# Moving the second normalisation, its turn and the gate of half the batches from an attention loop into the expert rounds behind it

## The chip, the core and the metric

The kernel runs on one core of a Trainium2 chip. The metric is the time of one execution on the device in microseconds (us), as the median of several runs. Below, a row of the profile is taken from one further execution, recorded by the hardware profiler. PE is TensorE's matmul, PEld its weight load, DVE is VectorE, ACT is ScalarE, POOL is GpSimd, and SP is the sync engine whose queue issues most of the DMAs. All of them run their own instruction lists and meet at semaphores.

## The reference

For x of 64 batches × 128 tokens × 128 features and a context of 64 × 120 × 128:

```
x = x + cross_attention(layernorm(x), ctx, ctx, bias)      # 16 heads of 64, scale 128**-0.5, bias 128 x 120
z = layernorm(x)
affinity = softmax(z @ gate_w.T)                           # over 8 experts, then transposed to experts x tokens
gating, idx = top_k(affinity, 32)                          # each expert takes 32 of a batch's 128 tokens
for each expert: h = silu(z[idx] @ w_gate.T) * (z[idx] @ w_up.T);  y = h @ w_down.T     # inner width 512
x = x + scatter_add(idx, gating * y)
```

All arrays are float32. The layernorms have no weights.

## The kernel before

Float32 products of TensorE are made of float16 ones: each operand is split into a high and a low float16 part, and three products (high×high, high×low, low×high), called thirds, are summed. The splitting costs a cast (ACT or POOL makes the high part) and a subtraction (POOL or DVE makes the low part).

**Attention, `attention()`.** One slot t works on one batch in four groups of four heads; the stages of one batch are spread over several slots, so that each slot holds pieces of several batches. Slots 5 to 62 run as a hardware loop with two slots in its body, those ahead and behind are unrolled (the ones behind, 63 to 67, drain the pipeline). In every slot SP issues, in this order, a DMA transpose of one group's float16 parts of the softmax weights and outputs (line 276), the load of a context, a second transpose, the load of a slice of the experts' weights, two transposes, and the load of x; each transpose waits until DVE (line 596) and POOL (line 333) have written the parts.

The second layernorm of batch b and its gate run in the same slots: DVE takes the statistics of the residual sum in slot b+3 (line 576), aggregates them in slot b+4 (line 535, for two batches in one: b and the one whose first layernorm is due), POOL forms (variance + eps) to the power −0.5 (lines 345 and 353, on two columns), DVE normalises (line 583), ACT and POOL split the result into `xg_hi` and `xg_lo` (lines 477 and 386), PE turns the float32 result (line 746), ACT copies the turned batch into SBUF (line 463), PE multiplies it by the gate's 8 columns in float32 (line 755), and ACT copies the logits (line 466).

**Routing, class `Routing`.** For 32 batches at a time: the maximum over the experts and the difference to it (`shift`, DVE), the exponent (ACT), sums and quotients (`shares`, DVE), a turn on PE, the copy of the turned affinities (`fetch`), four `take`s (each the 8 largest of every row, their indices, and their replacement by a low value), the gains, a regrouping on PE, and the tokens' numbers (`tokens`). The instance "first" serves batches 0 to 31 and stands in the last attention slots. The instance "later" serves batches 32 to 63: its shift, exponent and shares stand right ahead of the experts, its takes in the first steps of the experts.

**Experts, `experts()`.** Four rounds of 16 batches, 8 steps (one expert each) in a round. In a step PE makes four quarters of `projections` (gate and up products for 128 of the 512 inner features, 24 matmuls of 512 columns in a quarter), `down` of the step before behind quarter 2, and pieces of `gather` (the next round's tokens by products with one-hot rows) and `scatter` (the last round's results back to their tokens). ACT applies silu (line 1174), splits off the high parts of the hidden values (line 1181) and of the outputs (line 1187), and copies gathered tokens (line 1164). DVE multiplies gate and up (line 1269), weighs the outputs (line 1277) and makes one-hot rows (line 1253); POOL makes the low parts (lines 1225 and 1231). SP's order in a step is: a store of the results of the round before (line 1017), in even steps the DMA transpose of one-hot rows for the next round (`turn`, line 1026), then four DMAs that move an expert's outputs (`move`, line 1009), which wait for POOL's low part of these outputs. In round 0 all steps are unrolled; in rounds 1 to 3 steps 2 to 7 form a loop.

Of the kernel before, what the change touches and what calls it, by code (L numbers as in the profile page):

```python
# [13 lines left out]
WSCALE = 16.0  # L14
FRONT = 5
# [7 lines left out]
def cross_attention_moe_kernel(nc, x, ctx_t, bias, wqkv_t, wp_t, gate_t, ffn_w, out):  # L23
# [22 lines left out]
    with ExitStack() as ctx:  # L46
# [26 lines left out]

        attention(nc, locals())
# [3 lines left out]
def attention(nc, v):  # L78
# [7 lines left out]
    x_in0, pick, regroup, CAP = (v[n] for n in ("x_in0", "pick", "regroup", "CAP"))  # L86

    with ExitStack() as ctx:
# [84 lines left out]
        proj_written, x1_ready = sem("proj_written"), sem("x1_ready")  # L173
        regroup_ready, pick_padded = sem("regroup_ready"), sem("pick_padded")
# [19 lines left out]

        def live(b):

            return not isinstance(b, int) or 0 <= b < B
# [13 lines left out]
        def slots(eng, slot, end=last, loop_end=loop_end, first=first):  # L211
# [88 lines left out]
        def _(pool):  # L300
            pool.memset(ident[:, :], 0.0).then_inc(pool_chain, 1)
            pool.memset(half[:, :], -0.5).then_inc(const_ready, 1)
# [33 lines left out]
            def slot(t, par):  # L336
# [4 lines left out]
                pool.wait_ge(stats_ready, t + 2)  # L341
                if some(t + 1):
                    pool.wait_ge(rstd_ready, t + 1)
                alone(pool)
                pool.tensor_scalar(vpe[:, :], mv[:, :, 1], EPS, None, ALU.add).then_inc(vpe_ready, 1)
                pool.wait_ge(vpe_ready, t + 2)
                alone(pool)
                if some(upto(t + 1)):
                    pool.wait_ge(xn_ready, upto(t + 1))
                if some(t - 4):  # L350
                    pool.wait_ge(xn2_ready, t - 4)
                alone(pool)
                pool.tensor_tensor(rstd[:, :], vpe[:, :], half[:, :], ALU.pow).then_inc(rstd_ready, 1)
# [28 lines left out]
                if live(t - 4):  # L382
# [27 lines left out]
        def _(act):  # L410
# [10 lines left out]
            def step(t, par, g):  # L421
# [3 lines left out]
                if isinstance(t, int) and t == 0 and g == 0:  # L425
# [3 lines left out]
                                         scale=WSCALE).then_inc(wp_hi_ready, 1)  # L429
                if live(tw):  # L430
# [19 lines left out]
                if gw == 2:  # L450
                    if live(tw - 4):
                        act.wait_ge(x2T_written, tw - 3)
# [7 lines left out]
                    if live(tw - 4):  # L460
# [3 lines left out]
                if gw == GROUPS - 1 and live(tw - 4):  # L464
# [8 lines left out]
                if g == 2 and live(t - 4):  # L473
# [24 lines left out]
        def _(dve):  # L498
            dve.wait_ge(const_ready, 7)

            def step(t, par, g):
# [22 lines left out]
                if g == 0:  # L524
                    if live(t + 1):
                        dve.wait_ge(x_stats_ready, t + 2)
                    if live(t - 4):
# [6 lines left out]
                    for k in [k for k, b in ((0, t + 1), (1, t - 4)) if live(b)]:  # L534
# [841 lines left out]
```

## Time and profile before

| what | value |
|---|---|
| time, median of 3 runs (lowest to highest) | 1020.72 us (1020.68 to 1021.39) |
| the profiled execution's own time | 1020.3 us |
| its span (first to last instruction) | 1018.2 us |
| busy PE, PEld | 967.5 us (95%), 797.6 us (78%) |
| busy DVE, ACT, POOL | 875.7 us (86%), 835.6 us (82%), 736.8 us (72%) |

A busy time is the sum of an engine's instructions; what an engine waits inside the span is the rest. The shares are means over two very different stretches, the attention (up to about 722 us) and the experts (the remainder), so a stretch has to be read by itself. The profile's page also divides the chain of work that ended last by engine; rows of a view are named "engine, line, operation, output<-inputs, shape".

### The profile page before, as it was taken

Reading aid. Unit: us, or ns where it says so; the run is one execution under the profiler, and the core shown is the slowest. Engines: PE = TensorE matmul, PEld = TensorE weight load, DVE = VectorE, ACT = ScalarE, POOL = GpSimd, SP = SyncE. Lnnn points to the kernel's source line nnn. Section 1 sums busy time; section 2 is a strip of 40 time slices with the busy share of each in tenths; the row PEclk is TensorE's granted clock in tenths of the full one; section 3 lists DMA queues with packets and bytes.
Section 4 is the critical chain, followed back from the end, with each engine's and each line's share of the span. In section 5 each row is a group of like instructions: output and inputs, shape, how many; then the busy total and the mean of one; then the engine's idle time right before and its main releaser. Section 6 shows DMA issues by size and latency. Waiting matters only on the chain. (4 is left out here: it accounts for less than half of the span.)

```text
span 1018.2 us, 46564 instructions
## 1 busy us (share of the span) xinstructions
PE 967.5 (95%) x13512; PEld 797.6 (78%) x13512; DVE 875.7 (86%) x3910; ACT 835.6 (82%) x2521; POOL 736.8 (72%) x1156
## 2 busy tenths in 40 slices
PE   4999999999999999999999999996899999999995
PEld 3788888988898888888888889985466666666764
DVE  5999999999999999999999999998866565655553
ACT  5889999999999999999999999983677677677561
POOL 7777777777777777777777777765477677677673
PEclk9999999999999999999999999996999999999998
DMA  3999998998988988998889989887412232231212
GB/s 113 170 160 175 172 175 162 173 174 168 172 168 171 171 169 169 170 172 169 172 170 171 172 170 174 170 152 122 57 43 53 55 71 49 55 73 32 63 41 73
DMA packets 457488, 135.21 MB, mean 133 GB/s; under 512 B 434400, under 2 KB 450784, under 8 KB 457440
## 3 DMA queue, kind: packets, MB, share of 16 engines
q1 hardware_dynamic: 456576, 132.44, 68.5%
q10 hardware_dynamic: 864, 2.16, 0.6%
q8 instruction: 26, 0.43, 0.2%
q14 instruction: 22, 0.18, 0.1%
HBM read 16.58 MB, written 4.19 MB: 20 GB/s over the span
## 5 line engine op out<-in xcount | busy, mean ns | idle before, releaser
L484 ACT ACTIVATE probs<-neg,negmax 128x120 f32<-128x120 f32 x1024 | 320.3, 387 | 48.8 <-DVE negmax L519 48.2
L519 DVE CUSTOM_DVE_ANT_0 neg<-bk_s,bias_sb 128x120 f32<-128x120 f32 x1024 | 226.3, 274 | 4.4 <-PE bk_s L675 2.6
L325 POOL CAST parts<-probs 128x480 f16<-128x480 f32 x256 | 152.3, 595 | 99.0 <-ACT probs L484 99.0
L333 POOL TENSOR_TENSOR parts<-o_sb,parts 128x256 f16<-128x256 f32 x256 | 171.9, 671 | 47.5 <-ACT parts L449 47.2
L1225 POOL TENSOR_TENSOR hid<-hid_f,hid 128x512 f16<-128x512 f32 x128 | 168.8, 1324 | 44.6 <-ACT hid L1181 44.1
L675 PE MATMUL bk_s<-qk 64*128 64x120 f32 x2048 | 181.4, 295 | 6.2 <-DVE negmax L519 3.2
L596 DVE TENSOR_TENSOR parts<-probs,parts 128x480 f16<-128x480 f32 x256 | 171.9, 671 | 0.0
L1269 DVE TENSOR_TENSOR hid_f<-bk_u,silu 128x512 f32<-128x512 f32 x128 | 88.2, 690 | 85.2 <-POOL hid L1225 40.0
L675 PEld LDWEIGHTS bk_s<-qk 64*128 64x128 f32 x2048 | 135.0, 186 | 28.1 <-issue 6.7
L441 ACT COPY qk<-bk_a 128x496 f32<-128x496 f32 x256 | 146.2, 571 | 1.9 <-PE bk_a L662 1.9
L718 PE MATMUL bk_o<-v_hi,w_f 120*128 120x65 f16 x1024 | 121.5, 196 | 3.6 <-DVE o_sb L569 2.4
L720 PE MATMUL bk_o<-v_hi,w_f 120*128 120x65 f16 x1024 | 121.0, 194 | 0.0
L719 PE MATMUL bk_o<-v_lo,w_f 120*128 120x64 f16 x1024 | 120.5, 192 | 0.0
L660 PE MATMUL bk_a<-xT,x_in 128*128 128x128 f16 x512 | 113.2, 221 | 2.9 <-ACT qk L441 2.5
L449 ACT CAST parts<-o_sb 128x256 f16<-128x256 f32 x256 | 105.7, 413 | 8.7 <-DVE o_sb L569 8.7
L1181 ACT CAST hid<-hid_f 128x512 f16<-128x512 f32 x128 | 79.3, 620 | 40.7 <-DVE hid_f L1269 39.8
L662 PE MATMUL bk_a<-xT,x_in 128*128 128x128 f16 x512 | 112.1, 219 | 0.0
L661 PE MATMUL bk_a<-xT,x_in 128*128 128x128 f16 x512 | 112.0, 219 | 0.0
L661 PE MATMUL bk_a<-ctx_hi,x_in 128*128 128x120 f16 x512 | 110.8, 216 | 0.0
L662 PE MATMUL bk_a<-ctx_lo,x_in 128*128 128x120 f16 x512 | 110.8, 216 | 0.0
L660 PE MATMUL bk_a<-ctx_hi,x_in 128*128 128x120 f16 x512 | 110.7, 216 | 0.0
L702 PE MATMUL bk_y<-wp_hi,w_f 128*128 128x128 f16 x512 | 101.3, 223 | 9.8 <-DMA w_f<-parts 8.9
(178 smaller groups left out, 3448.6 us busy)
## 6 DMA issues: line engine op xcount, KB each, us to landing
y_all<-y SPq DMA_DIRECT2D x128, 64.0 KB, 2.0
wst<-ffn_w SPq DMA_DIRECT2D x64, 96.0 KB, 2.8
w_f<-parts SPq DMA_TRANSPOSE x264, 3.7
x_sb<-x SPq DMA_DIRECT2D x64, 64.0 KB, 2.5
out<-x_sb SPq DMA_DIRECT2D x16, 256.0 KB, 2.2
ctx_f<-ctx_t SPq DMA_DIRECT2D x64, 60.0 KB, 2.6
w_f<-wqkv_t ACTq DMA_DIRECT2D x3, 512.0 KB, 5.5
x_in<-wp_t ACTq DMA_DIRECT2D x1, 512.0 KB, 6.3
```

What stands on the lines that cost most here:

```text
L325: pool.tensor_copy(p_parts[g][:, 0, :, 0:K], probs[g % 2][:, :, :]).then_inc(p_hi_ready, 1)
L333: pool.tensor_tensor(o_parts[g5][:, 1, :, :], o_sb[g5 % 2][:, :, :], o_parts[g5][:, 0, :, :], ALU.subtract).then_inc(o_lo_ready, 1)
L441: nc.scalar.copy(qk[pw][:, gw, :], bk_a[:, 0:QK]).then_inc(qk_ready, 1)
L484: e = nc.scalar.activation(probs[g % 2][:, i, :], neg[g % 2][:, i, :], ACT.Exp, bias=negmax[g % 2][:, i:i + 1], scale=-1.0)
L519: r = nc.vector.tensor_tensor_reduce(out=neg[g % 2][:, i, :], in0=bk_s[i % 2][:, (i // 2) * K:(i // 2 + 1) * K], in1=bias_sb[:, :], scale= ...
L596: nc.vector.tensor_tensor(p_parts[g1][:, 1, :, 0:K], probs[g1 % 2][:, :, :], p_parts[g1][:, 0, :, 0:K], ALU.subtract).then_inc(p_lo_ready, 1)
L660: nc.tensor.matmul(out, lh, rh, start=True, stop=False)
L661: nc.tensor.matmul(out, ll, rh, start=False, stop=False)
L662: return nc.tensor.matmul(out, lh, rl, start=False, stop=True)
L675: m = nc.tensor.matmul(bk_s[h][:, j * K:(j + 1) * K], qk[p1][r, g, j * S:(j + 1) * S], qk[p1][r, g, GP * S + j * K:GP * S + (j + 1) * K], ...
L718: nc.tensor.matmul(bk_o[:, i * OW:(i + 1) * OW], ph, v_hi[p2][0:K, h, :], start=True, stop=False)
L1225: nc.gpsimd.tensor_tensor(hid[1][par][:, ic, :], hid_f[ic % 2][:, :], hid[0][par][:, ic, :], ALU.subtract).then_inc(hid_lo_ready, 1)
```

## The change

Batches 32 to 63 leave the second layernorm and the gate of the attention slots (`live2`): there these run for batches 0 to 31 alone, in slots up to 36. The loop of slots is split in two at slot 35, with slots 35 and 36 unrolled between them. For batches 32 to 47 the same work stands in expert round 0, for 48 to 63 in round 1 (16 batches in each), and round 1 is unrolled as round 0 is. There the statistics are taken in step 0, the aggregates, the power (one instruction on 16 columns) and the first normalised four batches in step 1, the other twelve batches up to step 3; ACT and POOL split four batches at a time (512 columns); SP turns the float16 parts by two DMA transposes of 8 batches each in steps 2 and 3; PE multiplies them in steps 3 and 4 by float16 parts of the gate's weights, which were multiplied by 256; DVE adds the two sums of each batch's logits. The routing of each 16 batches follows in steps 5 to 7 of the same round, with the exponent on ACT between two silus. The routing in the stretch ahead of round 0 and the takes in steps 0 to 4 of round 0 are gone.

```diff
+        def live2(b):
+            return 0 <= b < NORM2_SLOTS if isinstance(b, int) else in_norm2[0]
...
-            with eng.Fori(FRONT, loop_end - 1, 2) as t:
+            in_norm2[0] = True
+            with eng.Fori(FRONT, norm2_end - 1, 2) as t:
+                slot(t, FRONT % 2)
+                slot(t + 1, (FRONT + 1) % 2)
+            for t in range(norm2_end, norm2_end + 2):
+                slot(t, t % 2)
+            in_norm2[0] = False
+            with eng.Fori(norm2_end + 2, loop_end - 1, 2) as t:
...
+                if live(t + 1) or live2(t - 4):
...
-                if live(t - 4):
+                if live2(t - 4):
...
-                if isinstance(r, int) and r == 0:
+                if isinstance(r, int) and r < 2:
                     for e in range(2, E):
                         step(r, e, e % 2, gather, False)
...
-        route = Routing(nc, v, "later", y_flat[:, E * M * D:].bitcast(F32), AHEAD, R, bk_c, bk_c)
+        routes = [Routing(nc, v, f"later{p}", route_scratch[:, :], p + 2, p + 3, bk_aff, bk_idx, route_wide) for p in range(2)]
...
+            def turn_normed(p, pair):
+                sp.wait_ge(lower2_ready, 4 * p + 2 * pair + 2)
+                alone(sp)
+                if p + pair:
+                    sp.wait_ge(gate2_written, 2 * p + pair)
+                    alone(sp)
+                b = 16 * (p + 2) + 8 * pair
+                for i, half in ((0, xg_hi), (1, xg_lo)):
+                    sp.dma_start_transpose(x2T[:, i, :, :], half[:, b:b + 8, :].rearrange("p a b -> p (a b)")
+                                           ).then_inc(x2T_moved, 16)
...
                     if e % 2 == 0 and r1 < R:
                         turn(r1, m)
+                    if r < 2 and e in (2, 3):
+                        turn_normed(r, e - 2)
                     move(r, e)
...
+            def gate_logits(p, pair):
+                pe.wait_ge(x2T_moved, 32 * (2 * p + pair + 1))
+                for k in range(8):
+                    at = bk_logits[:, 2 * E * (8 * pair + k):2 * E * (8 * pair + k + 1)]
+                    nc.tensor.matmul(at, x2T[:, 0, k, :], gate_parts[:, 0, :, :].rearrange("p a b -> p (a b)"),
+                                     start=True, stop=False)
+                    t = nc.tensor.matmul(at, x2T[:, 1, k, :], gate_parts[:, 1, :, :].rearrange("p a b -> p (a b)"),
+                                         start=False, stop=True)
+                t.then_inc(gate2_written, 1)
...
                 projections(r, e, n, 0)
+                if r < 2 and isinstance(e, int) and e == 7:
+                    routes[r].regrouped(pe)
...
                 projections(r, e, n, 2)
-                if isinstance(n, int) and n == 0:
-                    route.turn(pe)
-                if isinstance(n, int) and n == TOKENS_STEP:
-                    route.regrouped(pe)
+                if r < 2 and isinstance(e, int) and e in (3, 4):
+                    gate_logits(r, e - 3)
...
                 projections(r, e, n, 3)
+                if r < 2 and isinstance(e, int) and e == 5:
+                    routes[r].turn(pe)
...
+            def upper2(p, q):
+                b = 16 * (p + 2) + 4 * q
+                act.wait_ge(xn2b_ready, 4 * p + q + 1)
+                nc.scalar.copy(xg_hi[:, b:b + 4, :], xn2[:, q % 2, :, :]).then_inc(upper2_ready, 1)
...
                 gate(n, 0)
                 if with_gather and odd:
                     x_in_part(r + 1, m, 1)
+                if prep and e in (2, 3):
+                    upper2(r, 2 * (e - 2))
                 gate(n, 1)
+                if prep and e == 5:
+                    routes[r].exponent(act, 1.0 / GSCALE)
                 hid_hi(n, 0, odd)
...
                 gate(n, 3)
+                if prep and e in (2, 3):
+                    upper2(r, 2 * (e - 2) + 1)
                 if not first:
                     y_hi(n - 1)
...
-            route.exponent(act)
...
+                if prep and e == 1:
+                    deviation(r)
                 for ic in range(IC - 1):
                     hid_lo(n, ic, odd)
+                    if prep and e in (2, 3) and ic == 0:
+                        lower2(r, 2 * (e - 2))
                 if not first:
                     y_lo(n - 1)
+                if prep and e in (2, 3):
+                    lower2(r, 2 * (e - 2) + 1)
+            def deviation(p):
...
+                nc.gpsimd.tensor_tensor(rstd2, vpe2, half2[:, :], ALU.pow).then_inc(rstd2_ready, 1)
+            def lower2(p, q):
+                b = 16 * (p + 2) + 4 * q
+                pool.wait_ge(upper2_ready, 4 * p + q + 1)
+                nc.gpsimd.tensor_tensor(xg_lo[:, b:b + 4, :], xn2[:, q % 2, :, :], xg_hi[:, b:b + 4, :],
+                                        ALU.subtract).then_inc(lower2_ready, 1)
...
+            def prepare(p, e, ic):
+                route = routes[p]
+                if e == 0 and ic in (1, 3):
+                    stats_of(p, ic // 2)
+                if (e, ic) == (1, 0):
+                    aggregate(p)
+                if (e, ic) in ((1, 3), (2, 1), (2, 3), (3, 1)):
+                    normed(p, (4 * (e - 1) + ic - 2) // 2)
+                if (e, ic) == (5, 0):
+                    gate_sum(p)
+                    route.shift(dve)
+                if (e, ic) == (5, 2):
+                    route.shares(dve)
+                if (e, ic) == (6, 0):
+                    route.fetch(dve)
+                if e == 6:
+                    for what in range(3):
+                        route.take(dve, ic, what)
+                if (e, ic) == (6, 3):
+                    route.gains(dve)
+                if (e, ic) == (7, 0):
+                    route.tokens(dve)
...
                 hidden(n, 0)
+                if prep:
+                    prepare(r, e, 0)
```

`stats_of` issues 8 statistics, `aggregate` 16 aggregates, `normed` 4 normalisations of 128×128, `gate_sum` one reduction of 256 columns to 128. `prepare(r, e, ic)` stands behind each of the four `hidden(n, ic)` of DVE's step.

## Rows read from the trace of the kernel before

**Rows 1.** Windows: stretch, length, busy (instructions) of PE, PEld, DVE, ACT, POOL; clock, DMA share, GB/s.

```profile
100.00:648.00 548.00, 541.80 (x8783) 489.38 (x8780) 546.02 (x2911) 514.58 (x1716) 416.36 (x780) 1.00 0.90 171
663.00:722.00 59.00, 45.45 (x582) 37.44 (x580) 54.81 (x246) 36.23 (x124) 30.83 (x52) 0.80 0.75 131
...
740.00:789.00 49.00, 49.00 (x454) 31.83 (x453) 32.05 (x57) 35.99 (x78) 38.80 (x30) 1.00 0.23 50
```

**Rows 2.** Waits of SP's queue, 100 to 400 and 648 to 722 us: total, times, longest.

```profile
SPq L209 <- DVE parts L596: 1.7, 8, 0.3
...
SPq L209 <- DVE parts L596: 12.9, 12, 2.6
```

**Rows 3.** Timeline of SP's queue, one slot: first issue and the same of the next.

```profile
469.80 1.43 SPq L276 DMA_TRANSPOSE w_f<-parts  x1
...
480.26 1.44 SPq L276 DMA_TRANSPOSE w_f<-parts  x1
```

**Rows 4.** Lines of DVE by form, 400 to 610 us: busy, mean ns, idle before.

```profile
L583 DVE TENSOR_SCALAR xn<-x_sb,mv,rstd 128x128 f32 x20 | 7.1, 355 | 0.0
...
L576 DVE BATCH_NORM_STATS2 stats<-x_sb 128x6 f32 x20 | 5.6, 279 | 0.0
L535 DVE BATCH_NORM_AGGREGATE mv<-stats 128x2 f32<-128x6 f32 x40 | 4.8, 160 | 0.0
```

**Rows 5.** Waits of DVE, 663 to 722 us.

```profile
DVE xn L583 <- POOL rstd L353: 1.1, 1, 1.1
```

**Rows 6.** Timeline of ACT at the experts' start: start, length, operation, idle before.

```profile
723.19 0.42 ACT L836 ACTIVATE y_all<-y_all 128x256 f32<-128x256 f32 x1 [1.60 <-DVE y_all L828]
723.62 1.28 ACT L1215 ACT_TABLE_LOAD   x1
724.91 0.20 ACT L1215 ACTIVATE y_f<-gain 128x1 f32<-128x1 f32 x1
```

**Rows 7.** Timeline of all engines, step 3 of round 0.

```profile
746.75 0.38 PE L1068 MATMUL bk_g<-x_in,ffn_hi 128*128 128x512 f16 x1
...
746.79 0.61 ACT L1187 CAST y<-y_f 128x512 f16<-128x512 f32 x1
...
747.48 1.16 POOL L1231 TENSOR_TENSOR y<-y_f,y 128x512 f16<-128x512 f32 x1 [0.61 <-ACT y L1187]
...
748.71 2.41 SPq L1009 DMA_DIRECT2D y_all<-y  x4
...
751.16 0.22 PE L1082 MATMUL bk_y<-ffn_hi,hid 128*128 128x128 f16 x1
751.21 0.22 PE L1083 MATMUL bk_y<-ffn_hi,hid 128*128 128x128 f16 x1
751.25 1.25 SPq L1026 DMA_TRANSPOSE hot<-hot_t  x1
```

**Rows 8.** The one-hot tile `hot`, transposed by DMA: from issue to landing.

```profile
DMA to landing us min/median/max: 3.1/3.1/4.8
```

**Rows 9.** Timeline, step 5 of round 0 and the start of step 6.

```profile
766.49 0.68 DVE L1269 TENSOR_TENSOR hid_f<-bk_u,silu 128x512 f32<-128x512 f32 x1
...
772.20 0.38 PE L1068 MATMUL bk_g<-x_in,ffn_hi 128*128 128x512 f16 x1
```

**Rows 10.** Lines of DVE, 740 to 1000 us: a one-hot and the maxima of a take.

```profile
L1253 DVE TENSOR_TENSOR back<-iota,pick 128x1024 f32 (+1 forms) x16 | 24.5, 1532 | 0.0
...
L875 DVE MAX8 y_all<-y_all 128x8 f32<-128x128 f32 x4 | 1.0, 278 | 0.0
```

**Rows 11.** Lines of POOL by form, 400 to 610 us: the power and the add.

```profile
L353 POOL TENSOR_TENSOR rstd<-vpe,half 128x2 f32<-128x2 f32 x20 | 21.2, 1061 | 5.2 <-POOL vpe L345 5.2
...
L345 POOL TENSOR_SCALAR vpe<-mv 128x2 f32<-128x2 f32 x20 | 4.4, 220 | 0.2
```

**Rows 12.** Windows at the end of the kernel, columns as in rows 1.

```profile
1004.40:1007.80 3.40, 0.55 (x10) 0.38 (x7) 0.69 (x1) 0.62 (x1) 1.15 (x1) 1.00 0.01 1
1011.20:1014.60 3.40, 3.13 (x30) 3.13 (x31) 1.73 (x3) 0.00 (x0) 0.00 (x0) 0.50 0.13 51
```

More of the change, by code:

```diff
@@ L571, in step @@
                                             ALU.mult).then_inc(o_ready, 1)
-                if g == X1_GROUP and live(t - 3):
+                if g == X1_GROUP and live2(t - 3):
                     dve.wait_ge(x1_ready, t - 2)
@@ L786, with __init__ @@
 class Routing:
-    def __init__(self, nc, v, name, scratch, first, end, bk_aff, bk_idx):
+    def __init__(self, nc, v, name, scratch, first, end, bk_aff, bk_idx, wide=None):
         self.nc, self.first, self.end, self.n = nc, first, end, end - first
@@ L1192, in step @@
                 first = isinstance(n, int) and n == 0
+                prep = r < 2 and isinstance(e, int)
                 if not first:
@@ L1295, in add, with stats_of, aggregate @@
                     in1=at, op0=ALU.mult, op1=ALU.add).then_inc(out_ready, 1)
+            def stats_of(p, half):
+                for k in range(8 * half, 8 * half + 8):
+                    a = nc.vector.bn_stats(stats2[:, k, :], x_sb[:, 16 * (p + 2) + k, :])
+                a.then_inc(stats2_ready, 1)
+            def aggregate(p):
+                dve.wait_ge(stats2_ready, 2 * (p + 1))
+                if p:
+                    dve.wait_ge(rstd2_ready, p)
+                for k in range(16):
+                    a = nc.vector.bn_aggr(mv2[:, k, :], stats2[:, k, :])
+                a.then_inc(mv2_ready, 1)
@@ new lines, in normed @@
+            def normed(p, q):
+                dve.wait_ge(rstd2_ready, p + 1)
+                if 4 * p + q > 1:
+                    dve.wait_ge(lower2_ready, 4 * p + q - 1)
+                for k in range(4):
+                    a = nc.vector.tensor_scalar(xn2[:, q % 2, k, :], x_sb[:, 16 * (p + 2) + 4 * q + k, :],
+                                                mv2[:, 4 * q + k, 0:1], rstd2[:, 4 * q + k:4 * q + k + 1],
+                                                ALU.subtract, ALU.mult)
+                a.then_inc(xn2b_ready, 1)
@@ L1324, in step @@
                 hidden(n, 3)
-                if early:
-                    route.take(dve, n, 2)
-                if isinstance(n, int) and n == TOKENS_STEP:
-                    route.tokens(dve)
-                    nc.vector.nop().then_inc(pick_ready, 1)
+                if prep:
+                    prepare(r, e, 3)
                 if with_scatter:
@@ L1332, in step @@
                         add(r - 1, m, bk_q[m])
-            route.shift(dve)
             hot_rows(M)
-            route.shares(dve)
             rounds(dve, step)
```

123 lines of the change are left out of this document (78 added, 45 removed).

## The prediction

> **What bounds the kernel now.** I read the windows first [rows 1]. The attention loop (100 to 648 us) has DVE busy 546.02 of 548.00 us and PE 541.80, so both look like the limit. Then the waits of SP's queue: from 100 to 400 us it waited 1.7 us in 8 waits [rows 2]. Its list of issues for one slot runs from the transpose at 469.80 to the same place at 480.26 us with only issuing in between [rows 3]: 10.46 us, and the loop's mean slot is 10.53. So SP, which issues 4 transposes and 3 loads in every slot, is a third limit, and it is full where DVE is. In the last slots, 648 to 722 us, SP waits 12.9 us for DVE [rows 2]; there DVE is the bound alone (54.81 of 59.00 us, PE 45.45) [rows 1]. In the expert rounds PE is busy 49.00 of 49.00 us and DVE 32.05 [rows 1]: an instruction that makes PE wait is paid in full, one on DVE, ACT or POOL only if PE comes to wait for it.
>
> **Removed from the loop.** Batches 32 to 63 lose on DVE one normalise, one statistics and one of two aggregates: 0.355 + 0.279 + 0.160 = 0.79 us a slot [rows 4]; PE loses a transpose and a gate product, ACT two copies and a cast, POOL a subtraction. In slots 36 to 59 SP still issues the same seven, so I take its 10.46 us against the slot's 10.53 as what is left: 0.06 a slot, 24 slots, **−1.4** (bounds: 0, and 24 × 0.79 = 19 if SP can be hurried). From slot 60 on DVE is the bound: 5 slots × 0.79 = 4.0, and the drain's wait of DVE for the deviation, 1.1 [rows 5], goes too: **−5.1** (3 to 6). At the experts' start the later routing's exponent leaves the space ahead of the table load at 723.62; ACT had stood 1.60 us before it for DVE's shift [rows 6]: **−1.3** (0.6 to 2.8). Round 1 unrolled and the loop split in two: I take **−0.5** (0 to 0.7). Gains: 8.3.
>
> **Added to rounds 0 and 1, four stalls of PE.** The path is normed (DVE), upper2 (ACT), lower2 (POOL), two transposes (SP), 32 gate products (PE, ahead of down). The first three have some steps' room, SP has not. In step 3 of round 0 PE comes to the first instruction of down at 751.16. SP's order puts the new transposes behind the move of expert 1 (748.71 to 751.12, for it waits for POOL's 1.16 us, which waits for ACT's cast at 746.79) and behind the turn of the one-hot rows (751.25, 1.25 us) [rows 7]. The new cast ahead of that ACT cast (128×512, 0.61 as the cast itself) moves the row 0.6 later. So the two new transposes go out at about 752.6 and 753.9. They have the size of the turn (8 blocks), which lands 3.1 us after its issue [rows 8], so the later lands at 757.0 and, with the 0.6, at 757.6: 6.5 us after PE was there. In step 4 the second pair stands behind the move of expert 2, which follows down of expert 2, the very next thing PE does after the first stall. Three steps take 25.45 us (746.75 [rows 7] to 772.20 [rows 9]), 8.4 each; so in the trace the move that starts at 748.71 follows a down that began one step before 751.16, at 742.8, by 5.9 us (DVE, ACT and POOL in turn). From the first stall's end it is 5.9 to the move, 2.4 for its issues, 1.3 for the first transpose's issue, 3.1 for the second to land, 0.6 for the new cast and 0.5 for the products and gaps: 13.8. PE is back at the same place after 8.4: 5.4. In round 1 a store goes ahead, one issue more, as one of the move's four (2.41 / 4 = 0.6 [rows 7]): 7.1 and 6.0. Sum **+25.0** (22 to 28).
> The products themselves, 64 with 16 columns each: two matmuls of 128 columns start 0.05 us apart [rows 7], so at most 3.2, and it may be less: **+2** (0 to 3.2).
>
> **The clock after the stalls.** After PE's idle 3.4 us at the end (busy 0.55 of 1004.40 to 1007.80) the granted clock is 0.50 in the window 1011.20 to 1014.60, with PE busy 3.13 of 3.40 [rows 12]: the 1.2 GHz level. The drain, 663 to 722 us with PE busy 45.45 of 59.00, has a mean of 0.80 [rows 1]. So I expect each of the four stalls to be followed by half clock, at a loss between half of one such window of 3.40 us (1.7) and all of it (3.4): 2.2 each, **+8.8** (0 to 14).
> The Trainium skill (TensorE: Matmul & The Clock Gate, the section on HAM oscillation) says that groups of matmuls parted by waits for DMA fall to half clock each time, which rows 12 show for one gap. By it the 8.8 stays in the sum for all four stalls; if no stall here did it, the sum would be 1052.
>
> **The routing of rounds 2 and 3, inside the steps.** *Step 5:* the exponent stands in ACT's order between the second gate and the cast of the first hidden, so each of its two table switches (1.28 us each, [rows 6]) is in the chain hidden, sum and shift (three DVE operations, 1.2), load 1.28, exponent 0.3, cast and the gather's copies 1.3, load 1.28, silu 0.6, hidden 0.68, shares 1.0. Counted from the hidden that starts at 766.49 [rows 9] these 8.3 end at 774.8; PE wants the shares after projections 3, where the next step would start, 772.20 [rows 9]: 2.6 late. I take 0.8 off, because that hidden can start earlier when the old takes and tokens no longer stand before it: 1.8 a round, **+3.6** (2 to 5).
> *Step 6:* DVE now has the fetch (0.3), four takes (three passes of 0.28 each [rows 10], two in the last, with value loads and gaps some 1.1 each, 4.0 in all), four hiddens (2.7), a one-hot (1.53 [rows 10]), gated 0.69, gains 0.4: 9.6 us from 2.6 us into the step, so its indices stand at 12.2; PE, at regrouped one set of 24 matmuls into step 7, is there at 9.4: 2.8, less 0.2 for overlap, **+5.2** for two rounds (3 to 7).
> *The power on 16 columns.* On 2 columns it takes 1.061 us, the add beside it 0.220 [rows 11]. If most of it is a fixed cost, 16 columns take about 1.1; if it goes per column, (1.061 − 0.220) × 8 = 6.7. I take 3, between them; POOL stands in the chain of hiddens (38.80 busy of 49.00 us [rows 1], its parts nearly without room), so what is over 1 us reaches PE: 2 a round, **+4** (0 to 11.4).
> Statistics (16 × 0.28 = 4.5), aggregates (16 × 0.16 = 2.6) and normalise (16 × 0.355 = 5.7) per round lie on DVE in steps 0 to 3, which is idle 17 of 49 us there [rows 1]: nothing; without that cover, 12.8 a round. Taken away in round 0 are the old takes of steps 0 to 4, also under PE: nothing.
>
> **Sum.** 25.0 + 2 + 8.8 + 3.6 + 5.2 + 4 = 48.6 lost, 1.4 + 5.1 + 1.3 + 0.5 = 8.3 gained: +40.3. The span was 1018.2, and the profiled execution with the 2.1 us around it 1020.3: 1020.3 + 40.3 = 1060.6. The median of the runs stands 0.4 above that execution: **1061**.
>
> **Rivals.**
> *The clock holds and the power is a fixed cost* (for: it is one gap only that rows 12 show, and stalls here lie between full steps): 1061 − 8.8 − 4 = 1048.
> *DVE was the loop's bound and SP merely kept up* (for: DVE 99.6% busy; an SP that is never early would also show no waits; against: 10.46 us of issues without a pause): the loop gives 19 for 1.4, 1061 − 17.6 = 1043.
> *The power goes per column* (for: nothing in the rows parts a fixed cost from one per column): 11.4 for 4, 1068.
> *Each table switch costs more than its load row*, because ACT is drained around it (against: at 723.62 load and next operation stand 1.29 apart [rows 6]): four switches, at as much again as the load, 1.3 each: 5.2, 1066.
> The Trainium skill (ScalarE: Activation LUTs, What ACT_TABLE_LOAD costs) gives 1.28 us for the load, as rows 6, and 1.38 more for the drain, which rows 6 do not show.
> *The other side: the tokens' way is short enough.* If SP sends the new transposes 6.5 us earlier than I say, they land before PE is there; then stalls, their clock, and with them most of the routing's lateness fall away: 1061 − 25.0 − 8.8 − 3.6 − 5.2 − 4 = 1014. It decides at a landing before 751.2 in step 3 of round 0; against it stands SP's order, which rows 7 show in full.
>
> **How the numbers follow.** Forecast 0.47; clock holds 0.20; DVE-bound loop 0.12; power per column 0.08; the drains 0.04; the other side 0.06; the rest, 0.03, above 1078 or within 2 us of no change. The range 8 in 10 goes from 1036 (the DVE-bound loop with some of the clock kept, below 1043) to 1078 (the power per column, 1068, with the clock at its upper 14 and the stalls at 28); the case at 1014 and what lies over 1078 are left out. The forecast's own range is 1053 to 1069. A difference of 0.2%, 2 us, is about what a measurement of this kernel can tell from none. Faster 0.06 is the other side; the same 0.02; slower 0.92, all other cases.
>
> **What would show it.** In the trace after: PE waiting some 6 us for the transposes at gate_logits, four times; the granted clock at 0.50 behind each; five table loads of ACT; PE waiting about 2 us ahead of routes.turn and of regrouped; the power's duration on 16 columns; SP's queue still without waits in slots 37 to 59 and a slot of 10.4 to 10.5 us there. I am wrong if the loop's second half is shorter by 0.5 us a slot or more (SP was no bound), or if the transposes are issued before the move and the turn have gone out.

## The result, and the profile of the changed kernel

The changed kernel takes 1079.59 us (median of 4 runs, 1079.3 to 1080.0), the kernel before 1020.75 us: a ratio of 1.0573 [1.0559, 1.0586], 58.8 us slower. The direction was forecast; the size (1061, range up to 1078) was not. The profiled execution of the changed kernel has a span of 1077.7 us, 59.5 more than before.

The windows of the changed kernel answer to [rows 1]. A row gives the stretch and its length, the busy time of PE, PEld, DVE, ACT and POOL with the number of instructions, the granted clock, the DMA share and the GB/s:

```profile
100.00:390.00 290.00, 287.03 (x4650) 259.09 (x4648) 287.76 (x1542) 271.83 (x909) 219.74 (x414) 1.00 0.91 171
430.00:640.00 210.00, 204.19 (x3299) 178.63 (x3297) 204.17 (x1055) 189.51 (x595) 158.17 (x277) 1.00 0.90 169
740.00:810.00 70.00, 51.91 (x419) 32.20 (x417) 44.51 (x71) 36.41 (x73) 38.36 (x32) 0.85 0.22 43
810.00:880.00 70.00, 53.53 (x476) 34.48 (x476) 48.79 (x95) 38.10 (x81) 42.00 (x36) 0.93 0.27 61
```

The first line is the attention with the second layernorm, the second line without it: DVE and PE are no longer full there (204 of 210 us), and yet no time is gained. In the expert rounds PE, which was busy all the time, stands idle a quarter of 740 to 810 us, and the clock is granted at 0.85.

Two places in SP's queue show the loop's pace. In the waits of SP from 390 to 648 us there is one line, and one slot of the second loop in its timeline is again a list without a pause:

```profile
SPq L222 <- DVE parts L620: 0.3, 1, 0.3
```

```profile
526.26 1.42 SPq L296 DMA_TRANSPOSE w_f<-parts  x1
527.97 0.65 SPq L265 DMA_DIRECT2D ctx_f<-ctx_t  x1
529.00 1.48 SPq L296 DMA_TRANSPOSE w_f<-parts  x1
530.85 0.60 SPq L275 DMA_DIRECT2D wst<-ffn_w  x1
531.84 3.30 SPq L296 DMA_TRANSPOSE w_f<-parts  x2
535.48 0.56 SPq L255 DMA_DIRECT2D x_sb<-x  x1
537.00 1.45 SPq L296 DMA_TRANSPOSE w_f<-parts  x1
```

Between the issues, 0.3 to 0.4 us go to register and semaphore instructions, and 0.96 us ahead of the last issue, where the loop's branch stands. Over slots 39 to 59 a slot takes 10.59 us (before 10.54).

The waits of PE from 722 to 921 us (total, times, longest) say where the expert rounds lost:

```profile
PE bk_c L1170 <- DMA xg_lo<-xg_lo: 20.5, 4, 6.3
PE bk_u L1118 <- DVE hid_f L1369: 6.9, 7, 2.1
PE bk_h L924 <- DVE route_scratch L914: 4.8, 2, 2.4
PE bk_x L1103 <- ACT x_in L1227: 4.3, 4, 2.2
PE bk_h L883 <- DVE logits L872: 2.1, 2, 1.0
PE bk_c L1154 <- DVE x_sb L1393: 1.8, 1, 1.8
```

The first line is the gate products that wait for the transposes (four stalls), the third the regrouping that waits for the takes, the fifth the turn that waits for the shares. The second, fourth and sixth are waits for ordinary work of the rounds that came late.

An account of the 59.5 us, from the start of each expert step's first gate product in the two traces: step 1 of round 0 begins 0.8 us later than before, so the attention with the experts' start gained nothing (forecast −8.3). Steps 1 to 7 of round 0 are 30.9 us longer, round 1 is 27.8 longer, rounds 2 and 3 and the end are as before. In these two rounds PE is idle 40.4 us more than before: 20.5 for the transposes, 13.0 for late ordinary work, 4.8 for indices, 2.1 for shares. That leaves 18.3 us, of which the 64 gate products take 1.7 (0.027 us apart), and 16.6 us remain.

Most of the remainder is half clock. In these rounds the granted clock falls to 0.50, the 1.2 GHz level, in six stretches, in steps 3, 4 and 7 of either round: 757.2 to 770.9, 781.1 to 787.9, 811.8 to 815.3, 863.0 to 869.9, 880.1 to 886.9 and 910.8 to 914.2 us. PE works 30.5 us in them, 1.7 of it at the gate products. At full clock the other 28.8 us would be 14.4, so 14.4 us are lost to the clock: 9.0 behind the four stalls, 3.4 behind the two waits for the indices (2.41 us each), and 1.9 in step 3 of round 0 before its stall. The last 2.2 of the 16.6 us I can assign to nothing. The first and the third stretch, and one without a fall between them, which holds the 1.03 us of waiting for the shares:

```profile
757.20:770.90 13.70, 8.93 (x71) 6.03 (x69) 8.15 (x10) 4.08 (x9) 6.08 (x6) 0.50 0.36 78
788.00:811.00 23.00, 20.04 (x171) 12.06 (x168) 17.49 (x40) 17.08 (x34) 13.25 (x11) 1.00 0.19 36
811.80:815.30 3.50, 3.50 (x12) 1.54 (x11) 3.37 (x6) 1.78 (x5) 1.26 (x2) 0.51 0.30 75
```

By step, in us (before, after):

| step | 1 | 2 | 3 | 4 | 5 | 6 | 7 |
|---|---|---|---|---|---|---|---|
| round 0 | 9.68, 10.40 | 8.08, 12.13 | 8.60, 20.32 | 8.25, 16.91 | 8.60, 9.96 | 8.08, 8.08 | 8.61, 13.02 |
| round 1 | 12.66, 15.11 | 8.08, 8.43 | 8.85, 19.58 | 8.08, 17.03 | 8.85, 9.96 | 8.08, 8.08 | 8.85, 13.01 |

SP's queue and PE in step 3 of round 0, from the timeline, answer to [rows 7]:

```profile
756.59 2.41 SPq L1045 DMA_DIRECT2D y_all<-y  x4
760.04 1.24 SPq L1062 DMA_TRANSPOSE hot<-hot_t  x1
761.38 1.26 SPq L1074 DMA_TRANSPOSE xg_lo<-xg_hi  x1
762.69 1.32 SPq L1074 DMA_TRANSPOSE xg_lo<-xg_lo  x1
```

```profile
765.87 0.20 PE L1170 MATMUL bk_c<-gate_parts,xg_lo 128*128 128x16 f16 x1 [3.79 <-DMA xg_lo<-xg_lo]
...
766.48 0.31 PE L1134 MATMUL bk_y<-ffn_lo,hid 128*128 128x128 f16 x1
766.59 0.31 PE L1132 MATMUL bk_y<-ffn_hi,hid 128*128 128x128 f16 x1
```

The order is the one forecast: move, turn, the two new transposes, landing at 765.8. Behind the stall the products of down stand 0.107 us apart in place of 0.055. Windows around it, 759.5 to 765.8 and 765.8 to 771.4:

```profile
759.50:765.80 6.30, 1.60 (x4) 0.28 (x3) 5.85 (x8) 3.06 (x7) 3.38 (x3) 0.50 0.66 135
765.80:771.40 5.60, 5.53 (x67) 5.51 (x68) 0.05 (x1) 0.20 (x1) 1.16 (x1) 0.55 0.01 3
```

PE was at the products 3.8 us early, not 6.5. Both ends had moved: counted from the start of the step, PE came 9.7 us in (4.4 before), for it had waited 3.2 us in step 3 and run at 0.50 since 757.2; the transposes landed 13.5 us in (forecast 10.9). What made the waits in steps 2 and 3 shows in the lines of DVE (busy, mean ns of one) and POOL, and in the timeline of both in step 3 of round 1:

```profile
L1418 DVE TENSOR_SCALAR xg_hi<-x_sb,route_scratch 128x128 f32<-128x128 f32 x32 | 27.6, 923 | 0.0
```

```profile
L1332 POOL TENSOR_TENSOR route_scratch<-route_scratch,half 128x16 f32<-128x16 f32 x2 | 5.9, 2932 | 0.2
```

```profile
854.39 3.67 DVE L1418 TENSOR_SCALAR xg_hi<-x_sb,route_scratch 128x128 f32<-128x128 f32 x4
854.60 1.16 POOL L1306 TENSOR_TENSOR y<-y_f,y 128x512 f16<-128x512 f32 x1 [0.32 <-ACT y L1250]
855.71 1.16 POOL L1338 TENSOR_TENSOR xg_lo<-xg_hi 128x512 f16<-128x512 f32 x1
856.83 1.16 POOL L1300 TENSOR_TENSOR hid<-hid_f,hid 128x512 f16<-128x512 f32 x1
857.99 1.21 DVE L1353 TENSOR_TENSOR hot_t<-iota,pick 128x1024 f16<-128x1024 f32 x1
```

The normalise, 0.355 us in [rows 4], takes 0.92 on average. The group of four lasts as long as POOL's three instructions beside it; one by one they are 0.33, 1.19, 1.19 and 1.19 us. It is so for all 32: ten take 0.33 us, with POOL idle or only just beginning beside them, and 22 take 1.18 to 1.20, each of which ends 0.08 us behind an instruction of POOL. The power on 16 columns takes 2.93 us (forecast 3).

### The profile page after: what moved, and what is told of

The parts are those of the page before. It is cut to its first block and busy times, and to the rows that moved or that the text cites. A ratio compares the mean times of both kernels' runs of the same rounds, so it can differ in the third digit from the quotient of the medians.

```text
span 1077.7 us, 45504 instructions
## 1 busy us (share of the span) xinstructions
PE 979.6 (91%) x13482; PEld 795.0 (74%) x13482; DVE 904.9 (84%) x3923; ACT 834.4 (77%) x2440; POOL 734.7 (68%) x1128
## 5 line engine op out<-in xcount | busy, mean ns | idle before, releaser
L346 POOL CAST parts<-probs 128x480 f16<-128x480 f32 x256 | 156.8, 612 | 110.7 <-ACT probs L508 110.6
L1300 POOL TENSOR_TENSOR hid<-hid_f,hid 128x512 f16<-128x512 f32 x128 | 161.4, 1267 | 61.4 <-ACT hid L1244 61.2
L620 DVE TENSOR_TENSOR parts<-probs,parts 128x480 f16<-128x480 f32 x256 | 175.7, 686 | 0.0
L729 PE MATMUL bk_y<-wp_hi,w_f 128*128 128x128 f16 x512 | 101.4, 223 | 19.2 <-DMA w_f<-parts 16.1
L1237 ACT ACTIVATE silu<-bk_g 128x512 f32<-128x512 f32 x128 | 76.8, 601 | 46.9 <-PE bk_g L1120 46.2
L688 PE MATMUL bk_a<-ctx_hi,x_in 128*128 128x120 f16 x512 | 111.0, 217 | 0.0
L689 PE MATMUL bk_a<-ctx_lo,x_in 128*128 128x120 f16 x512 | 111.0, 217 | 0.0
```

The costliest lines, as they stand in the source:

```text
L346: pool.tensor_copy(p_parts[g][:, 0, :, 0:K], probs[g % 2][:, :, :]).then_inc(p_hi_ready, 1)
L620: nc.vector.tensor_tensor(p_parts[g1][:, 1, :, 0:K], probs[g1 % 2][:, :, :], p_parts[g1][:, 0, :, 0:K], ALU.subtract).then_inc(p_lo_ready, 1)
L688: nc.tensor.matmul(out, ll, rh, start=False, stop=False)
L689: return nc.tensor.matmul(out, lh, rl, start=False, stop=True)
L1300: nc.gpsimd.tensor_tensor(hid[1][par][:, ic, :], hid_f[ic % 2][:, :], hid[0][par][:, ic, :], ALU.subtract).then_inc(hid_lo_ready, 1)
```

## The experiments

Each kernel was timed beside runs of the kernel before; the ratio is to these. The changed kernel's is 1.0573 [1.0559, 1.0586].

**SP's slots written out, in both kernels.**

```diff
-            slots(sp, slot, end=B + 3, loop_end=loop_end - 2)
+            for t in range(first, B + 3):
+                slot(t, t % 2)
```

> The changed kernel with SP's slots of the attention written out, all constants, in place of its two hardware loops; the other engines keep theirs. Theory (SP's list of issues and register instructions, 10.46 us a slot, bounds the slots without the second normalisation): without the register instructions a slot of SP is about 10.0, so the slots 37 to 59 go from 10.56 to 10.0-10.2 and the kernel from 1079.6 to 1068-1074. Rival (the slot is bound by PE, DVE or the DMA engines, and SP only keeps up): no change, 1078-1081, with SP now waiting some 0.4 us in every slot.

> The same edit in the kernel before, where the second normalisation is in every slot. Theory (DVE, 99.6% busy, is as full as SP there): 1018 to 1021, at most 0.3% faster, SP waiting for DVE. Rival (DVE's busy time holds slack, since its instructions are stretched while SP sets the pace): as much as in the changed kernel or more, 1005-1012.

Measured: the changed kernel 1072.2 us, 1.0488 [1.0466, 1.0510]; the kernel before 1021.86, 0.9994 [0.9984, 1.0005]. Slots 39 to 59 went from 10.59 to 10.20 us in the changed kernel and stayed at 10.54 in the one before. The window of the changed kernel with the new list:

```profile
430.00:640.00 210.00, 208.68 (x3415) 188.28 (x3412) 209.99 (x1091) 195.80 (x617) 163.58 (x286) 1.00 0.95 177
```

So SP set the pace where the second layernorm had gone, and DVE does where it is still there: both limits stood at nearly the same place. With SP out of the way DVE is full again, at a gain of 0.34 us a slot over the slots of the kernel before, though 0.79 us of its work had left. The lines of DVE there show the rest:

```profile
L566 DVE TENSOR_SCALAR xn<-x_sb,mv,rstd 128x128 f32 x20 | 14.0, 700 | 0.0
L581 DVE RECIPROCAL rsum<-bk_o 128x4 f32<-128x4 f32 x82 | 13.4, 163 | 0.0
L615 DVE SCALAR_TENSOR_TENSOR ffn_lo<-wst,ffn_hi 128x192 f32 x20 | 12.6, 628 | 0.0
```

In the same stretch of the kernel before, these took 608, 167 and 343 ns:

```profile
L541 DVE TENSOR_SCALAR xn<-x_sb,mv,rstd 128x128 f32 x20 | 12.2, 608 | 0.0
L590 DVE SCALAR_TENSOR_TENSOR ffn_lo<-wst,ffn_hi 128x192 f32 x20 | 6.9, 343 | 0.0
```

The two that read and write SBUF alone got 0.38 us longer in a slot; the one that reads PSUM did not. The subtraction `ffn_lo` met no instruction of POOL in the kernel before; with SP's slots written out it meets one in every slot and ends 0.21 us behind it.

**The normalise in another form.**

```diff
-                    a = nc.vector.tensor_scalar(xn2[:, q % 2, k, :], x_sb[:, 16 * (p + 2) + 4 * q + k, :],
-                                                mv2[:, 4 * q + k, 0:1], rstd2[:, 4 * q + k:4 * q + k + 1],
-                                                ALU.subtract, ALU.mult)
+                    a = nc.vector.scalar_tensor_tensor(out=xn2[:, q % 2, k, :], in0=x_sb[:, 16 * (p + 2) + 4 * q + k, :],
+                                                       scalar=mv2[:, 4 * q + k, 0:1],
+                                                       in1=rstd2[:, 4 * q + k:4 * q + k + 1].to_broadcast([S, D]),
+                                                       op0=ALU.subtract, op1=ALU.mult)
```

> The changed kernel with the 32 new normalisations on DVE written as scalar_tensor_tensor (the same subtraction and product, the second factor broadcast along the row) in place of tensor_scalar. Theory (the tensor_scalar of 128x128 takes 0.33 us alone but waits out every POOL instruction that runs, 1.19 us): each takes about 0.28 us in the new form, PE's waits for the hidden values and the gathered tokens in steps 2 and 3 (13 us in both rounds) fall to about 5, and some half clock goes with them: 1079.6 to 1066-1073. Rival (these waits come from the power on POOL, 2.94 us, and the normalise is covered): 1077-1080.

Measured: 1083.5 us, 1.0608 [1.0578, 1.0637], no gain. The new form was to take 0.28 us and did not, so the run decides nothing between the two theories: the new instruction waits as well, 960 ns on average.

```profile
L1418 DVE SCALAR_TENSOR_TENSOR xg_hi<-x_sb,route_scratch 128x128 f32<-128x128 f32 x32 | 28.9, 960 | 0.0
```

**The gate products later on PE, or the transposes earlier on SP.**

```diff
                 projections(r, e, n, 2)
-                if r < 2 and isinstance(e, int) and e in (3, 4):
-                    gate_logits(r, e - 3)
...
                 projections(r, e, n, 3)
+                if r < 2 and isinstance(e, int) and e in (3, 4):
+                    gate_logits(r, e - 3)
```

> The changed kernel with the gate products of steps 3 and 4 moved on PE from ahead of down to behind projections 3 of the same step; nothing else. Theory (PE waits 20.5 us in four places for transposes that land some 4 to 6 us after it is there, each wait followed by half clock): the waits fall below 4 us in sum and the half clock behind them goes, 1079.6 to 1050-1058. Rival (the lateness is handed on to the reduction of the logits in step 5 and to the shares): half of it, 1063-1070, with PE waiting longer for the shares.

Measured: 1058.46 us, 1.0336 [1.0295, 1.0378]. PE's waits for the transposes fall from 20.5 to 4.8 us; the shares wait 1.6 (2.1 before), so nothing is handed on. In rounds 0 and 1 the clock falls to 0.50 three times, for 3.4 us each, in place of six times for 41 us in all. The time came down by more (21.1 us) than these waits did (15.7).

```profile
PE bk_c L1170 <- DMA xg_lo<-xg_lo: 4.8, 3, 2.2
```

```diff
+                    if r < 2 and e in (1, 2):
+                        turn_normed(r, e - 1)
                     if e % 2 == 0 and r1 < R:
                         turn(r1, m)
-                    if r < 2 and e in (2, 3):
-                        turn_normed(r, e - 2)
                     move(r, e)
```

> The changed kernel with only SP's order changed: the two new transposes of each pair one step earlier in its list, ahead of the store's successor, the turn and the move (ahead of the moves of experts 1 and 2). Theory (SP's order behind turn and move makes the transposes late, by 3.7 us in step 3 and by the whole way over down of expert 2 in step 4): PE's waits for them fall from 20.5 to 6-10 us, less half clock, 1079.6 to 1060-1070. Rival (the lower parts themselves come too late, from POOL behind the outputs' lower part): waits of 16 us and more, 1074-1080.

Measured: 1068.46 us, 1.0445 [1.0417, 1.0472]. The time is in the theory's range, the waits lie between the two expectations: 12.2 us, 0.8 and 2.1 of them in the two steps 3, but still 5.0 and 4.3 in the two steps 4. SP's order makes the first pair late; the second pair is late with SP's order changed too. Its last upper cast stands on ACT behind the last silu of step 3, whose gate product PE makes only behind the first stall; that this is the cause is read from the order, not tried by itself.

**The power earlier, the normalise on ACT, the routing later.** Three kernels, each with one edit to the changed one:

```diff
-                if e == 0 and ic in (1, 3):
+                if e == 0 and ic in (0, 2):
                     stats_of(p, ic // 2)
-                if (e, ic) == (1, 0):
+                if (e, ic) == (0, 3):
                     aggregate(p)
```

> The changed kernel with the statistics of step 0 one place earlier on DVE (behind the first and third hidden) and the 16 aggregates at the end of step 0, so that POOL's power on 16 columns (2.94 us) falls into POOL's pause of 2.8 us in step 1 in place of behind it. Theory (the power and the wait ahead of it keep the low parts of the hidden values back, and PE waits 3 to 4 us for it in steps 1 and 2 of either round, with half clock behind): 1079.6 to 1068-1075. Rival (these waits come from the normalise on DVE alone): 1078-1081, with the same waits of PE in step 2.

Measured: 1079.07 us, 1.0557 [1.0540, 1.0575]: no difference to the changed kernel. In its trace step 2 of round 0 is 1.9 us shorter (10.24), so the power, or the work that leads to it, keeps PE waiting there; but in step 3 PE waits 4.5 us for the transposes (3.8 in the changed kernel).

```diff
+                for k in range(4):
+                    a = nc.scalar.activation(xn2[:, q % 2, k, :], x_sb[:, 16 * (p + 2) + 4 * q + k, :], ACT.Identity,
+                                             bias=shift2[:, 4 * q + k:4 * q + k + 1],
+                                             scale=rstd2[:, 4 * q + k:4 * q + k + 1])
+                a.then_inc(xn2b_ready, 1)
```

> The changed kernel with the 32 new normalisations taken from DVE and made by ACT (scale and bias per row, four ahead of each upper cast); DVE only forms -mean times deviation, one instruction on 16 columns a round. Theory (a DVE instruction that reads and writes SBUF in this way waits until POOL's instruction ends, so 32 of them cost DVE 29 us, and PE waits in step 3 for hidden values and gathered tokens): ACT's take 0.2-0.3 us each, PE's waits for DVE and the gathered tokens in step 3 (3.2 and 3.6 us) fall below 1.5 each, 1079.6 to 1070-1076. Rival (DVE is covered, the waits come from ACT's or POOL's order): 1079 or more, up to 1086, as ACT gets 8 us of work.

Measured: 1076.12 us, 1.0542 [1.0511, 1.0574]. The wait for hidden values fell from 6.9 to 2.3 us: the four behind the first normalise of a round, 4.6 us, are gone. But that for the transposes grew to 24.5 and one for ACT's silu to 3.5, and the gathered tokens did not come earlier, against the expectation (5.3 for 4.3 us).

```profile
PE bk_c L1171 <- DMA xg_lo<-xg_lo: 24.5, 4, 7.5
PE bk_x L1104 <- ACT x_in L1228: 5.3, 4, 2.7
...
PE bk_g L1119 <- ACT silu L1238: 3.5, 4, 1.2
PE bk_u L1119 <- DVE hid_f L1382: 2.3, 3, 0.8
```

In both, what PE saves ahead of the stall it waits in the stall: as long as the transposes end last, the other waits are partly hidden behind them.

```diff
+                if r < 2 and isinstance(e, int) and e == 6:
+                    routes[r].turn(pe)
                 projections(r, e, n, 1)
...
                 projections(r, e, n, 3)
-                if r < 2 and isinstance(e, int) and e == 5:
-                    routes[r].turn(pe)
+                if r < 2 and isinstance(e, int) and e == 7:
+                    routes[r].regrouped(pe)
```

The takes go to the places (6,1) to (7,0), the gains to (7,1), the tokens to (7,3) and the one-hot rows to the end of step 7; the first number is the step, the second the quarter.

> The changed kernel with the routing's later parts moved back: the turn of the shares on PE behind projections 0 of step 6 (before: end of step 5), the takes one quarter later, the regrouping behind projections 3 of step 7 (before: behind projections 0) and the tokens and the one-hot rows at the end of step 7. Theory (PE waits 1.0 us for the shares and 2.4 us for the indices in each round, and half clock behind the second makes step 7 4.4 us longer): steps 5 and 7 come within 1 us of their old length, 1079.6 to 1068-1072. Rival (the one-hot rows of the next round now come too late): step 0 of the next round is longer by what step 7 gains.

Measured: 1073.19 us, 1.0509 [1.0492, 1.0527]. Step 5 is back at 8.61 us and step 7 at 10.60 (13.02), step 6 takes 9.18 (8.08): most of the gain stays. The next step 0 is 0.3 us longer (8.34 for 8.08), so the rival is out; the time is 1.2 us above the theory's range.

**All of it together.**

> The changed kernel with all five edits: SP's slots written out, gate products behind projections 3, statistics early, normalise on ACT, routing late. By the sum of the parts (7 + 25 + 7 + 5 + 9) 1079.6 to 1020-1032; if the waits overlap or hand lateness on, 1032-1045; below the kernel before only if the attention's 8 us is kept and nearly every wait of PE in rounds 0 and 1 is gone.

Measured: 1037.06 us, 1.0149 [1.0132, 1.0166], in the second of the two ranges: the parts do not add up.

The next kernel spreads the chain further and lets DVE write the normalised values to PSUM and make the low part, which POOL made before:

```diff
-        xn2 = below.rearrange("p (i a b) -> p i a b", i=2, a=4)
+        xn2 = bk_h[:, :].rearrange("p (a b) -> p a b", a=4)
...
-                nc.gpsimd.tensor_tensor(xg_lo[:, b:b + 4, :], xn2[:, q % 2, :, :], xg_hi[:, b:b + 4, :],
+                nc.vector.tensor_tensor(xg_lo[:, b:b + 4, :], xn2[:, :, :], xg_hi[:, b:b + 4, :],
```

> The changed kernel with SP's slots written out, the statistics early, the normalise on DVE written to a bank of PSUM (the lower part then made by DVE too), its four parts spread over steps 2 to 4, the gate products in steps 4 and 5, the exponent in ACT behind the last silu of step 5, the turn of the shares in the middle of step 6, the takes from the third quarter of step 6 to the second of step 7, and the regrouping at the end of step 7. Theory (DVE's normalise waits for POOL only where it reads and writes SBUF; what is left of PE's waits is lateness of that chain): a normalise of 0.28-0.35 us, no wait of PE for the transposes, rounds 0 and 1 within 3 to 6 us of their old length each, 1015-1026. Rival (a DVE instruction is delayed whenever POOL works, or the rounds have no room on DVE and ACT at all): 1035 or more.

Measured: 1030.96 us, 1.0088 [1.0070, 1.0107], between the two expectations. The same normalise with its output in PSUM takes 405 ns on average, and four of them run beside POOL in 1.35 us (3.67 above). All 32 take 0.40 to 0.42 us, whether POOL works beside them or not:

```profile
750.77 1.35 DVE L1414 TENSOR_SCALAR bk_h<-x_sb,route_scratch 128x128 f32<-128x128 f32 x4
751.04 1.15 POOL L1305 TENSOR_TENSOR hid<-hid_f,hid 128x512 f16<-128x512 f32 x1
```

No wait for the transposes is left; the turn of the shares waits 7.1 us, as I had put it too early. So the turn went two quarters later, and the fetch and the takes one:

```diff
                 projections(r, e, n, 1)
...
-                if r < 2 and isinstance(e, int) and e == 6:
-                    routes[r].turn(pe)
...
                 projections(r, e, n, 3)
+                if r < 2 and isinstance(e, int) and e == 6:
+                    routes[r].turn(pe)
```

> The kernel of the run before (spread over steps 2 to 7) with the turn of the shares moved on PE from behind projections 1 of step 6 to behind projections 3, and fetch and takes one quarter later with it. Theory (what is left there is PE's wait of 3.5 us for the shares in step 6 of either round and the half clock behind it, 10.4 us in both): 1031 to 1020-1023, within 0.3% of the kernel before. Rival (the takes now make the indices late at the end of step 7 or the one-hot rows late in the next step 0): 1024-1031.

Measured: 1026.39 us, 1.0049 [1.0035, 1.0063]. That is in the rival's range, though not by its cause: neither indices nor one-hot rows come late. The shares no longer stall PE; a silu behind the two table loads does, 2.0 us in either step 6, which the last kernel removes:

```diff
+                if r < 2 and isinstance(e, int) and e == 5:
+                    gate_logits(r, 1)
                 projections(r, e, n, 1)
...
                 gate(n, 1)
+                if prep and e == 5:
+                    routes[r].exponent(act, 1.0 / GSCALE)
                 hid_hi(n, 0, odd)
```

> The kernel of the run before with the second gate products one quarter earlier in step 5 (ahead of projections 1), the logits' sum and shift behind the first hidden, and the exponent back between the second silu of step 5 and the first cast of the hidden. Theory (in step 6 PE waits 2.0 us in each round for a silu that stands behind ACT's two table loads, 1.28 us each, at the end of step 5; ACT has more room in the middle of step 5): 1026.4 to 1019-1022. Rival (the two loads cost PE the same wait wherever they stand, or the transposes of the second pair land behind PE in step 5): 1024-1028.

Measured: 1023.38 us, 1.0013 [1.0001, 1.0025], between the two expectations: of the 5.7% lost 0.13% is left, and the kernel before is not beaten. In its trace step 1 of round 0 begins 4.7 us earlier than before, and from there to round 2 it is still 10.5 us longer. PE's waits that remain, from 715 to 875 us, begin with

```profile
PE bk_u L1119 <- DVE hid_f L1363: 2.9, 6, 0.8
PE bk_x L1104 <- ACT x_in L1230: 2.7, 4, 1.2
```

None of its waits is longer than 1.3 us, and the clock stays at 1.00 through both rounds:

```profile
720.00:875.00 155.00, 146.72 (x1373) 92.10 (x1372) 119.56 (x267) 110.63 (x230) 112.17 (x86) 1.00 0.29 62
```

## Why the prediction was wrong, step by step

- **What bounds the loop: right, and the gain still too high.** SP's list was the bound of the slots without the second layernorm; writing it out shows it. But of the 8.3 us of gains, none is left in the sum. The loop's 1.4 was 0 (10.59 against 10.54 a slot). The last slots and the drain, forecast 5.1, gave 3.1 (the trace is 5.0 us behind that of before at slot 58 and 1.9 at the first expert step), and the experts' start 1.1 (1.3). Against these stand 5.0 us that I had put at −0.5 to 0: 2.2 up to slot 9, 1.7 from slot 36 to 39, where the unrolled slots 35 and 36 give way to the second loop, and 1.1 in the second loop. The 2.2 may be scatter: slot 9 begins at 110.8 us in the trace of before and 113.0 in that of the change, and in the other traces anywhere from 111.0 to 114.8. The cause of the 1.7 was not tried.
- **The four stalls: right in place and mechanism, 20.5 us for 25.0.** In the two steps 4 they are as forecast (5.9 and 6.3 for 5.4 and 6.0). In the two steps 3 they are shorter (3.8 and 4.5 for 6.5 and 7.1), because PE was later than I had it by more than the transposes were.
- **The clock: a term too short, 14.4 us for 8.8.** Behind the four stalls it was as forecast, 9.0. I had left out the half clock behind the waits for the indices, 3.4, though I had priced those waits, and the 1.9 in step 3 of round 0, where the clock falls at 757.2, before the first stall begins. Another 2.2 us are not assigned.
- **The normalise: the step that failed.** I had put the statistics, aggregates and normalise that lie on DVE at nothing, with 0.355 us for each normalise. That is the row of an instruction beside which POOL's own was about to end [rows 4]: it too ends 0.08 us behind one, and meets only its last 0.3 us. The same form for the first layernorm took 0.608 in the same view, and I did not ask why. At 0.92 the new ones cost DVE 14 us a round in place of 5.7, in three steps. Nor was the cover there: the 17 us that DVE is idle from 740 to 789 us lie in steps 2 to 7 of the kernel before, not 0 to 3, where from 722.3 to 755.4 us it is idle 8.4. With the power (2.93 us, forecast 3) the new work belongs to 13.0 us of PE's waits, where I had 4. In time the two part: 4.4 of the 13.0 stand ahead of the first normalise of their round (744.0 and 842.1 us), 8.6 behind it. With the normalise on ACT 4.6 of the 8.6 are gone; with its output in PSUM, among other changes, 2.5 are left. What the normalise alone cost in time no run shows, since in the single edits the saving of either goes into the next wait.
- **Shares and indices: 2.1 for 3.6 and 4.8 for 5.2;** products 1.7 for 2. (The 24 matmuls that the prediction puts ahead of the regrouping are those of a whole step; one quarter, 6 matmuls, stands there.)
- **The rivals.** The other side (landing in time) did not come about in this kernel; put behind projections 3, the products still wait 4.8 us for the transposes. That the clock would hold, and that the power goes per column, were wrong: 2.93 us for 16 columns against 1.06 for 2 would be, by a straight line through these two, 0.8 fixed and 0.13 a column. That DVE bound the loop was wrong as well, by the run with SP's slots written out. A table load costs its row: the first, at 792.84, begins as the silu before it ends and is followed by the exponent at 794.16.

```profile
792.18 0.65 ACT L1237 ACTIVATE silu<-bk_g 128x512 f32<-128x512 f32 x1
792.84 1.28 ACT L863 ACT_TABLE_LOAD   x1
794.16 0.31 ACT L863 ACTIVATE logits<-logits 128x128 f32<-128x128 f32 x1
```

The Trainium skill (ScalarE: Activation LUTs, What ACT_TABLE_LOAD costs) adds 1.38 us of drain to a switch; between these three rows there is no room for it, and the measurement decides.

Corrections to the sum: gains −8.3 to +0.8, which is +9.1; stalls −4.5; clock +5.6; normalise and power +9.0; the small terms −2.2; not assigned +2.2: 1060.6 + 19.2 = 1079.8. The two terms that miss most, the gains and the work on DVE, would by themselves have brought the sum to 1078.7. The stalls and small terms, 6.7 us too high, hid part of the miss, and that was luck.

## What to carry to other kernels

Work that is taken from a full engine gives back no more than the distance to the next full engine, and here a queue that only issues was 0.1 us behind: look for pauses in each queue before a gain is counted. A chain over five engines that ends in PE's order should be placed by where its last transfer lands, and each wait of PE be looked at for the half clock behind it, not only the longest. Here it stood behind the stalls of 3.8 us and more and the waits of 2.41, and not behind those of 1.03. With the chain spread (1030.96 us) it followed one of two waits of 3.54 us and not the other, so a wait's length alone does not tell it. Take an instruction's duration from a row whose neighbours on the other engines are those it will have.

## What the runs showed of the hardware that was not expected

DVE waits out instructions of POOL. A DVE normalise from SBUF to SBUF lasts 0.33 us alone, and beside an instruction of POOL until 0.08 us after that ends (0.92 on average, 0.96 with a second tensor from SBUF); writing to PSUM it takes 0.405 with POOL beside it or without, and statistics (0.277) and products that read PSUM (0.68) did not lengthen. The Trainium skill (SBUF — State Buffer, SBUF: two separate sides) says that a GpSimd instruction and a DVE instruction in a 2-port mode, or one with two inputs from SBUF beside a GpSimd instruction that reads SBUF, exclude each other from a shared pair of ports, for the whole instruction of whichever starts first. The three forms here agree with it: 923 and 960 ns against 405. In the attention the two instructions that grew by 0.38 us a slot, of the 0.79 that DVE was to be relieved of, also end just behind an instruction of POOL (0.08 and 0.21 us); that the same lock took this back is read from the trace, not tried.
